# Transposes of the probabilities and of the rounded hidden values moved from TensorE to DMA, in an attention and feed-forward kernel on eight cores

**Trace summary.** One profiled execution on the slowest core, in us unless ns is written; L12 is line 12 of the kernel. 1 busy time (PEld: TensorE's weight loads), 2 busy tenths in 40 slices (PEclk: granted clock), 3 DMA queues, 4 the chain that ended last, 5 costly groups with the idle time before them and its releaser, 6 DMA issues.

```text
span 1503.7 us, 21121 instructions; the slowest of 8 cores (1360.2 to 1503.7 us)
## 1 busy us (share of the span) xinstructions
PE 1399.4 (93%) x6658; PEld 641.0 (43%) x6658; DVE 720.3 (48%) x1348; ACT 611.4 (41%) x1017; POOL 179.8 (12%) x162
## 2 busy tenths in 40 slices
PE   0469998999999999999999999999999999999995
PEld 0234443444444444444444444444444444444442
DVE  3898866313343356666666623333333343333331
ACT  2446654033444432322332226444444454444443
POOL 2535300221011101101111100000000000000000
PEclk9999999878888888888888888888888888888887
DMA  9335554426666665555555463211111111111101
GB/s 286 123 105 171 167 164 137 158 80 183 187 205 185 214 178 149 170 166 155 160 172 167 138 187 105 77 36 35 36 36 42 35 56 44 36 36 36 36 29 43
DMA packets 66684, 177.61 MB, mean 118 GB/s; under 512 B 7440, under 2 KB 23824, under 8 KB 66448
## 3 DMA queue, kind: packets, MB, share of 16 engines
q1 hardware_dynamic: 54384, 132.74, 29.9%
q0 software_dynamic: 12192, 43.52, 9.1%
HBM read 142.68 MB, written 33.55 MB: 117 GB/s over the span
## 4 chain that ended last, share of the span: by engine, by line
PE 78%; DMA 1%; ACT 1%; issue 1%; DVE 0%; DVEq 0%; POOL 0%; ACTq 0%; SPq 0%; POOLq 0%
PE pb L608 34%; PE pb L638 34%; PE pb L659 4%; PE pb L623 4%; DMA stg<-w_c 1%; PE pb L650 1%; ACT pr L856 0%; ACT stg L897 0%; ACT ptb L884 0%; DVE wsum L760 0%; ACT ob L866 0%; ACT pr L873 0%; DVE fb L704 0%; DVE xr L843 0%; DVE mx L732 0%
## 5 line engine op out<-in xcount | busy, mean ns | idle before, releaser
L608 PE MATMUL pb<-big,tin 128*128 128x512 bf16 (+1 forms) x2048 | 572.3, 431 | 1.2 <-PEq L166 1.2
L638 PE MATMUL pb<-big,ptb 128*128 128x512 bf16 (+1 forms) x2048 | 567.7, 431 | 1.6 <-ACT ptb L884 1.6
L608 PEld LDWEIGHTS pb<-big,tin 128*128 128x128 bf16 x2048 | 219.4, 108 | 300.7 <-issue 278.1
L638 PEld LDWEIGHTS pb<-big,ptb 128*128 128x128 bf16 x2048 | 211.0, 108 | 242.4 <-issue 222.3
L723 DVE SCALAR_TENSOR_TENSOR fb<-pb,st,stg 128x512 f32<-128x512 f32 x128 | 96.1, 751 | 329.9 <-PE pb L608 329.3
L882 ACT COPY ptb<-pb 128x512 bf16<-128x512 bf16 x128 | 74.8, 584 | 372.9 <-PE pb L623 372.9
L884 ACT ACTIVATE ptb<-pb,st 128x512 bf16<-128x512 f16 x128 | 87.9, 686 | 271.0 <-PE pb L623 270.9
L704 DVE TENSOR_SCALAR_CACHE_REDUCE fb<-pb 128x512 f32<-128x512 f32 x128 | 88.4, 690 | 227.0 <-PE pb L608 224.4
L248 PE MATMUL pb<-xnT,wk 128*128 128x512 bf16 x512 | 120.7, 386 | 2.0 <-ACT xnT L397 2.0
L873 ACT ACTIVATE pr<-fb,st 128x512 f16<-128x512 f32 x128 | 98.3, 802 | 27.8 <-DVE st L745 27.8
L856 ACT ACTIVATE pr<-fb,st 128x512 bf16<-128x512 f32 x128 | 91.7, 717 | 7.6 <-DVE st L712 7.5
(11 more groups left out here) (80 smaller groups left out, 979.7 us busy)
## 6 DMA issues: line engine op xcount, KB each, us to landing
stg<-w_c SPq DMA_DIRECT2D x128, 512.0 KB, 4.8
x<-x_keys SPq DMA_DIRECT2D x32, 512.0 KB, 4.2
tab<-rope_c SPq DMA_DIRECT2D x32, 256.0 KB, 4.5
xr<-x_keys POOLq DMA_DIRECT2D x16, 512.0 KB, 4.6
partial<-xr POOLq DMA_DIRECT2D x16, 512.0 KB, 3.7
xr<-partial POOLq DMA_DIRECT2D x16, 512.0 KB, 5.9
out<-xr POOLq DMA_DIRECT2D x16, 512.0 KB, 3.5
big<-wk_c SPq DMA_DIRECT2D x8, 512.0 KB, 16.7
```

Of the source, the lines that this page charges most:

```text
L608: mm = e.matmul(FB[k % 2][:], tin[t % 2][:, j * 128:(j + 1) * 128], (big0[:, c * 4096 + j * 512:c * 4096 + (j + 1) * 512] if t < 16 else w ...
L638: mm = e.matmul(OB[h][:], ptb[k % 2][:, s * 128:(s + 1) * 128], (big1[:, c * 4096 + s * 1024 + h * 512:c * 4096 + s * 1024 + (h + 1) * 512 ...
```

**Starting point.**

| | us |
|---|---|
| median of 3 runs | 1359.78 |
| lowest and highest | 1357.28, 1365.05 |
| span of the profiled execution on its slowest core (core 1) | 1503.7 |
| span on core 4, of the same profiled execution | 1364.2 |

**Reference program.**

```python
xn = layernorm(x)
# attention
q = xn @ Wq.T + bq; k = xn @ Wk.T + bk; v = xn @ Wv.T + bv
q = q * t + rotate_every_two(q) * t
k = k * t + rotate_every_two(k) * t
probs = softmax(einsum('bsh,bth->bst', q, k) / sqrt(512))
attn = einsum('bst,bth->bsh', probs, v)
# feed-forward; act_quant: round(x * 127 / max|x| of the row)
# weight_quant: clip(round(w / mean|w|), -1, 1)
h = gelu(qlinear(layernorm(xn), w1, b1))
ffn = qlinear(h, w2, b2)
out = x + attn + ffn
```

**Modification.** The four transposes on TensorE and their eviction on ScalarE go. SP issues one transposing DMA per chunk (128 rows by 512 columns) from `pr` into a new buffer `pt` of 128x4096; the two PSUM banks of the transposes become two more banks for the first product, which now runs three chunks ahead. In feed-forward blocks VectorE takes the 1536 off again (`centre`), from float16 to bfloat16 in place, before the transfer. In attention, ScalarE does its eight exponentials and then the output eviction of the block before. On SP's queue, the staging of the weights follows the eight transposes of a block.

```diff
             wv = sb(es_b, "wv", [128, 8192], BF16)
             fb = sb(es_b, "fb", [128, 4096], F32)
             pr = sb(es_b, "pr", [128, 4096], BF16)
-            ptb = [sb(es_b, f"ptb{i}", [128, 512], BF16) for i in range(2)]
+            pt = sb(es_b, "pt", [128, 4096], BF16)
             ob = sb(es_b, "ob", [128, H], BF16)
             obT = sb(es_b, "obT", [128, H], BF16)
...
             w1s = [big0[:, c * 4096:c * 4096 + 2048].bitcast(F8) for c in range(8)]
             w2s = [big1[:, c * 4096:c * 4096 + 2048].bitcast(F8) for c in range(8)]
-            FB, TB, OB, VB = pb[0:2], pb[2:4], pb[4:6], pb[6:8]
+            FB, OB, VB = pb[0:4], pb[4:6], pb[6:8]
 
             p_bb = sem("p_bias_loaded")
...
+                    def transpose(t, c):
+                        if t < 16:
+                            e.wait_ge(p_ex, 8 * t + c + 1)
+                        else:
+                            e.wait_ge(p_ce, 8 * (t - 16) + c + 1)
+                        if t:
+                            e.wait_ge(p_pv, 8 * (t - 1) + c + 1)
+                        e.dma_start_transpose(
+                            out=pt[:, c * 512:(c + 1) * 512].rearrange("p (s q) -> p s q", s=4),
+                            in_=pr[:, c * 512:(c + 1) * 512]).then_inc(p_tr[c], 16)
+
+                    def follow(i, c):
+                        for k in abs_chunks(i, c):
+                            stage(8 + k + 3)
+                        k = quant_chunk(i, c)
+                        if k is not None:
+                            if k + 3 < 64:
+                                stage(72 + k + 3)
+                            spill(k)
+
+                    for u in range(11):
+                        stage(u)
+                    for i in range(32):
+                        if i == 16:
+                            for c in range(7):
+                                e.wait_ge(p_pv, 8 * 15 + c + 1)
+                                e.dma_start(out=w2s[c], in_=w2q_d[c]).then_inc(p_w2[c], 16)
+                        transpose(i, 0)
+                        if i == 16:
+                            e.wait_ge(p_pv, 8 * 15 + 8)
+                            e.dma_start(out=w2s[7], in_=w2q_d[7]).then_inc(p_w2[7], 16)
+                        for c in range(1, 8):
+                            transpose(i, c)
+                        if i:
+                            follow(i - 1, 7)
+                        for c in range(7):
+                            follow(i, c)
+                        if i == 14:
+                            e.wait_ge(p_sp[0], 16 * 32)
+                            e.wait_ge(p_sp[1], 16 * 32)
+                            for c in range(8):
+                                e.wait_ge(p_f, 8 * 15 + c + 1)
+                                e.dma_start(out=w1s[c], in_=w1q_d[c]).then_inc(p_w1[c], 16)
+                                if c == 0:
+                                    e.dma_start(out=stg[:], in_=d["b1_bc"]).then_inc(p_b1, 16)
...
                     def front(t, c):
                         k = 8 * t + c
-                        if k >= 2:
-                            e.wait_ge(p_fev, k - 1)
+                        if k >= 4:
+                            e.wait_ge(p_fev, k - 3)
                         if c == 0 and t >= 2:
                             e.wait_ge(p_in[t % 2], 16 * (t // 2))
                         if t == 16:
                             e.wait_ge(p_w1[c], 16)
                         for j in range(8):
-                            mm = e.matmul(FB[k % 2][:], tin[t % 2][:, j * 128:(j + 1) * 128],
+                            mm = e.matmul(FB[k % 4][:], tin[t % 2][:, j * 128:(j + 1) * 128],
                                           (big0[:, c * 4096 + j * 512:c * 4096 + (j + 1) * 512] if t < 16
                                            else w1s[c][:, j * 512:(j + 1) * 512]),
                                           start=(j == 0), stop=(j == 7))
                         mm.then_inc(p_f, 1)
 
-                    def transposes(t, c):
-                        k = 8 * t + c
-                        e.wait_ge(p_p, k + 1)
-                        if k >= 2:
-                            e.wait_ge(p_tev, k - 1)
-                        half = t >= 16
-                        dst = TB[k % 2].bitcast(F16 if half else BF16)
-                        src, ident = (prh, identh) if half else (pr, identb)
-                        for s in range(4):
-                            tr = e.transpose(dst[:, s * 128:(s + 1) * 128],
-                                             src[:, c * 512 + s * 128:c * 512 + (s + 1) * 128], ident[:])
-                        tr.then_inc(p_tr, 1)
-
                     def second(t, c):
-                        k = 8 * t + c
-                        e.wait_ge(p_tev, k + 1)
+                        e.wait_ge(p_tr[c], 16 * (t + 1))
                         if c == 0 and 1 <= t <= 16:
                             e.wait_ge(p_oa, 2 * t)
                         if c == 0 and t > 16:
@@ -635,7 +655,7 @@
                             e.wait_ge(p_w2[c], 16)
                         for s in range(4):
                             for h in range(2):
-                                mm = e.matmul(OB[h][:], ptb[k % 2][:, s * 128:(s + 1) * 128],
+                                mm = e.matmul(OB[h][:], pt[:, c * 512 + s * 128:c * 512 + (s + 1) * 128],
                                               (big1[:, c * 4096 + s * 1024 + h * 512:c * 4096 + s * 1024 + (h + 1) * 512]
                                                if t < 16 else w2s[c][:, s * 1024 + h * 512:s * 1024 + (h + 1) * 512]),
...
                         if 1 <= i <= 16:
                             out_transposes(i - 1)
-                        if i >= 0:
-                            transposes(i, 0)
                         if i + 1 < 32:
-                            front(i + 1, 1)
+                            front(i + 1, 2)
                         if 1 <= i <= 16:
                             if i == 6:
                                 e.wait_ge(p_mw, 3)
                             out_product(i - 1)
-                        for c in range(1, 8):
-                            if c >= 2 and i + 1 < 32:
-                                front(i + 1, c)
+                        for c in range(8):
                             if i >= 0:
-                                transposes(i, c)
-                                second(i, c - 1)
-                        if i >= 0:
-                            second(i, 7)
+                                second(i, c)
+                            if c + 3 < 8 and i + 1 < 32:
+                                front(i + 1, c + 3)
 
                 @blk.vector
...
 
+                    def centre(t, c):
+                        e.wait_ge(p_qz, 8 * (t - 16) + c + 1)
+                        e.tensor_scalar(out=pr[:, c * 512:(c + 1) * 512], in0=prh[:, c * 512:(c + 1) * 512],
+                                        scalar1=-MAGIC, scalar2=None, op0=ALU.add).then_inc(p_ce, 1)
+
                     def softmax_sum(t):
                         nonlocal nl
-                        e.wait_ge(p_p, 8 * t + 8)
+                        e.wait_ge(p_ex, 8 * t + 8)
                         e.reduce_sum(stc(LS), lp[t % 2][:], axis=AX.X).then_inc(p_l, 1)
                         e.wait_ge(p_l, nl + 1)
...
                                                        scalar=stc(SC2 + t % 2), in1=xr[j % 2][:, h * 512:(h + 1) * 512],
                                                        op0=ALU.mult, op1=ALU.add).then_inc(p_od, 1)
+                        if i >= 16:
+                            centre(i, 0)
+                            centre(i, 1)
                         for c in range(8):
-                            if c == 2:
+                            if c == 3:
                                 if 1 <= i <= 16:
                                     t = i - 1
...
@@ -802,6 +830,9 @@
                                 hidden_evict(i + 1, c)
                                 if c:
                                     hidden_max(i + 1, c - 1)
+                            if i >= 16 and c < 3:
+                                centre(i, 2 * c + 2)
+                                centre(i, 2 * c + 3)
                             if c == 0:
                                 if i == 6:
                                     e.wait_ge(p_abA, 32)
...
                 def _(e):
                     def exp(t, c):
                         e.wait_ge(p_eb, t + 1)
-                        if c == 0:
-                            if t >= 2:
-                                e.wait_ge(p_l, 2 * (t - 1))
-                            if t:
-                                e.wait_ge(p_tr, 8 * t)
+                        if c == 0 and t >= 2:
+                            e.wait_ge(p_l, 2 * (t - 1))
+                        if t:
+                            e.wait_ge(p_tr[c], 16 * t)
```

(95 more changed lines are left out.)

**Effect.** Slower: a run takes 5.5% more time than it did.

The changed kernel takes 1434.44 us (median of 4 runs, 1428.29 to 1442.8), 1.0548 times the kernel before (95% interval 1.0495 to 1.0601): 5.5% slower. In some executions the cores of one die show a lower granted clock and the time is longer (1491.87 us once with the kernel before); all ratios, and the times given for experiments 4 and 5, are of the other executions.

What follows compares the result with a forecast made beforehand. The prediction took TensorE to bound both changed stages and summed 1359.8 - 56 (transposes) + 15 (stall) + 12 (output eviction) + 9 (weight staging) = 1340 us, range 1304 to 1405.

Steps and rivals of the forecast that it cites:

- What the transposes on TensorE were worth: TensorE, attention and feed-forward: transposes cost 0.22 us a chunk on the bounding path; removing all 256 gains 56 us.
- the evictions on ScalarE: ScalarE loses its evictions of the transposes, but was off the path, so that is worth nothing.
- The stall at the head of a feed-forward block: Feed-forward block heads: 3.1 us left for a transfer taken as 4 us; stall 0.9 us in 16 blocks, 15 us.
- The staging of the weights: SP's queue: weight staging shares it with the transposes and waits behind them, 9 us.
- The later output eviction: Attention, ScalarE: output eviction behind eight exponentials instead of four, 2.9 us later; partly absorbed, charged 0.8 us a block, 12 us.
- The strongest way to the other side: Transposing transfer far slower, 8 us to land: 4.9 us more in 16 blocks (78 us), staging clogged, about 1400; slower 0.34.

Runs made afterwards that it cites:

- experiments 4 and 5: 4: plain copies instead of transposes in the changed kernel, 1300.8 us; 5: all weight stores issued by ScalarE, output store and reload held, 1358.1 us.

**Why the prediction was wrong.**

**The main cause.** The change made the kernel 5.5% slower through two waits for DMA, about half each: feed-forward took 31.8 us longer, attention 33.8. In feed-forward, the first transpose of each block ran into 1 MB of other traffic and mostly landed 4 to 8 us after its issue instead of 2.4: with the output store and the reload held back until the block's third second product, nothing else changed, the kernel went from 1434 to 1370 us. In attention, each transposing transfer kept SP busy for 1.17 us, and the weight loads and stores on the same queue stood behind eight of them: plain copies in place of the transposes (the values then reach the second product untransposed) took attention from 619.9 to 551.6 us, and plain copies with SP kept as busy by tiny transfers brought it back to 618.3.

**What the transposes on TensorE were worth: the forecast held, where nothing ate it.** The forecast took 0.22 us for each of 256 chunks, 56 us in all. In feed-forward this held: once the collision was gone, the period fell from 29.4 to 27.6 us in nearly all blocks, 8 times 0.22 us. In attention the changed kernel showed none of it: in blocks 2 to 6 the period was 38 to 40 us before and 41 to 43 after. There the chain of waits ran in good part through the weight loads before (48% of it from 400 to 480 us), and after through these and, by a quarter (26%), through SP's issuing of transposes. With plain copies those blocks took 35.6 us and attention 34.5 us less than in the kernel before, where the forecast counted 28. So the gain was there to be had, and the time to issue transposes ate it. The forecast put the evictions on ScalarE, which went with the transposes, at nothing; whether they, or the two more PSUM banks, make up the excess over 28 was not tested.

**The stall at the head of a feed-forward block: the first step that failed; right wait, wrong size.** The forecast found 3.1 us between the first chunk's centring and the moment at which TensorE needs it transposed, and took 4 us for the transfer's landing, 15 us in all. That term measured 58 us: with the store and the reload held back the 15 periods fell from 477.9 to 419.7 us. The room was right: 2.4 us alone gives no stall. The landing was guessed from a quiet load and from stores in another stage, and missed that the output evictions, which VectorE does just ahead of the centring, also start a 512 KB store and a 512 KB reload within 0.8 us of the first transpose. In one block the first transpose landed 6.9 us after its issue, and TensorE stood idle 4.19 us. It paid twice. After the stall the granted clock averaged 0.65 for 4.9 us: part of the stretch was at the lower of the two levels, 1.2 GHz, where it had been 2.4 GHz before the idle time. Two steps took 5.1 us instead of 3.5. So the feed-forward blocks that stalled most took about 34 us, against 29.4 before. The Trainium skill, "DMA: Bandwidth & Descriptors", section "Issuing engines are not separate DMA queues", says that DMAs started by different engines run on the same 16 DMA engines and interleave; this trace agrees, 2.4 us alone against up to 8.2 beside transfers of GpSimd's queue.

**The staging of the weights: the second step that failed.** The forecast charged 9 us, with no working, for staging behind the transposes, and 12 us for the later output eviction in attention. It counted the landing of a transpose, and put what its issue costs the queue that issues it at nothing. The 9 us measured 67: attention took 551.6 us with plain copies, and 618.3 with plain copies and SP kept busy as by transposes. A transposing transfer of 128x512 held SP for 1.17 us, a plain copy of the same bytes for 0.46. Eight of them, with the waits between, held SP for about 11 us of a block of 39, and SP issues in the order of its program: in one block a weight piece ready at 652.84 us was stored from 663.47 on, and VectorE waited 8.19 us for that buffer. VectorE's waits for weight stores went from 1.1 to 68 us, the scores were evicted late, and TensorE's wait for the attention output rose from 16 to 77 us. Instead of a gain of 28 us less 21, attention lost 34. With 58 us for the stall and 67 for the issue time in place of 15, 9 and 12, the forecast's own sum gives 1359.8 - 56 + 58 + 67 = 1429 us, against the measured 1434. The Trainium skill, "DMA: Bandwidth & Descriptors", in the same section "Issuing engines are not separate DMA queues", calls the sequencer's time to initiate a DMA usually small relative to the DMA itself; here it was 1.17 us of a landing of 2.4, and it was the price.

**The later output eviction: not a cause.** The forecast gave 12 us to ScalarE's eviction of the attention output behind eight exponentials. Put back behind four, with the transposes by DMA kept, it left the kernel at 1429 us and TensorE's wait for it at 70 us.

**The strongest way to the other side** was named as a slow transposing transfer, 8 us to land, and about 1400 us. Such landings did come at the heads of blocks, but not because the transfer is slow in itself: held apart from the other traffic it lands in 2.4 us. And staging did clog, yet by SP's issue time. Where it had 78 us for the heads of the blocks, 58 were measured.

What stays open: moving only the weight stores to ScalarE's queue (with the store and the reload held back) won about 11 us more and ended at 1358 us, level with the kernel before. The loads of the next weight pieces, still behind the transposes on SP, then cost VectorE 27.8 us of waits. A kernel with all staging off SP was not tried. The late landing at the head of a block is that of the transpose's 32 packets of 4 bytes, for its 512 packets of 256 bytes were through after 2.8 us in the block read packet by packet. Why these 32 start only at 3.5 us and later beside the store and the reload was not settled.

**What to carry to other kernels.**

When a transfer replaces work of an engine, price three things apart: how long it holds the queue that issues it, in order, against all that stands behind it; how long it takes to land; and which other transfers the same event starts. Then put the transfer that the busiest engine waits for ahead of the bulk traffic, by making that traffic wait for a later event: here one wait instruction, ahead of the output store and the reload, was worth 65 us. A wait that is taken away for one transfer can turn up at the next one in the same queue, as it did when one step of staging was moved ahead (waits for stores 68 to 51 us, now for the next piece) and when the weight stores went to ScalarE (27.8 us of waits for loads in their place).

**What the hardware showed that was not expected.**

A transposing DMA of 128 rows by 512 columns of two bytes holds SP for 1.17 us and lands in 2.4 us with the store and the reload out of its way; a plain copy of the same bytes takes 0.46 and 2.0. The transposing one moves in small packets: the page counts 205942 packets against 66684 before, 544 more for each of the 256 transposes, all under 512 bytes. Of these, 32 have 4 bytes, and the landing comes only behind them: beside the store and the reload they started 3.5 to 4.9 us after the issue in 13 of the 15 feed-forward blocks behind the first (core 7), against 1.85 us when these were held back. The Trainium skill, "VectorE: DVE Perf Modes", section "The three transpose paths", gives 1309 ns for a 128x128 transpose by DMA; four of them one after the other would be 5.2 us, an estimate from that page, and the 2.4 us measured for four tiles in one transfer is less than half of it.
